# A skip bias added by POOL in SBUF for half of the row tiles, in place of TensorE's bias products

**Profile.** How to read it: one execution, slowest core, us unless ns; L and a number is a source line. 1 busy time by engine, 2 the same in 40 slices (tenths; PEclk the granted TensorE clock), 3 DMA queues, 4 the chain that set the end, 5 groups by cost and what they waited for, 6 DMA issues and landing times.

```text
span 884.9 us, 17675 instructions
## 1 busy us (share of the span) xinstructions
PE 844.1 (95%) x6415; PEld 798.1 (90%) x6415; DVE 792.9 (90%) x1852; ACT 540.9 (61%) x1152; POOL 600.7 (68%) x508
## 2 busy tenths in 40 slices
PE   0899999999999999999999999999999999999993
PEld 0799999999999999999999999999999999999983
DVE  4688889999999899899999998999999989999982
ACT  1566766666666666666666666666666666666620
POOL 4655647777677677776777777767767777677455
PEclk9999999999999999999999999999999999999997
DMA  7345555566666666676666667676677666667554
GB/s 201 138 143 193 196 161 182 171 208 186 181 199 188 189 191 183 204 196 183 196 195 198 191 185 212 192 184 203 198 189 194 188 206 193 186 206 194 142 95 51
DMA packets 74323, 161.34 MB, mean 182 GB/s; under 512 B 14057, under 2 KB 39772, under 8 KB 74236
## 3 DMA queue, kind: packets, MB, share of 16 engines
q1 hardware_dynamic: 44186, 109.74, 38.8%
q0 software_dynamic: 28352, 48.89, 24.1%
q10 hardware_dynamic: 1698, 1.58, 0.6%
HBM read 98.29 MB, written 64.30 MB: 184 GB/s over the span
## 4 chain that ended last, share of the span: by engine, by line
PE 87%; DVE 4%; issue 2%; POOL 2%; DMA 1%; ACT 1%; ACTq 0%; DVEq 0%; SPq 0%; POOLq 0%
PE ps_y L1165 20%; PE ps_y L1170 10%; PE ps_kv L1180 9%; PE ps_hT L1153 9%; PE ps_y L1172 5%; PE ps_kv L1202 5%; PE ps_kv L1185 5%; PE ps_q L1180 5%; PE ps_sums L1211 5%; PE ps_hT_edge L1125 4%; PE ps_q L1185 3%; PE ps_kv L1205 2%; PE ps_e L1143 2%; PE ps_q L1190 1%; PE ps_kv L1194 1%
## 5 line engine op out<-in xcount | busy, mean ns | idle before, releaser
L520 POOL DMA_INDIRECT x_edge<-in_x,tile_rows x196 | 205.4, 1048 | 179.6 <-PE ps_e L1143 125.9
L647 ACT ACTIVATE normed<-x_in,shift,rstd 128x256 f32<-128x256 f32 x391 | 221.5, 591 | 0.0
L1165 PE MATMUL ps_y<-w_qs_high,hT_high 128*128 128x256 f32 (+1 forms) x782 | 218.5, 302 | 0.0
L1165 PE MATMUL ps_y<-w_qs_low,hT_high 128*128 128x256 f32 (+1 forms) x782 | 202.4, 281 | 0.0
L534 POOL DMA_INDIRECT out_rows<-final,tile_rows x98 | 160.3, 1636 | 34.3 <-issue 20.7
L868 DVE TENSOR_TENSOR hT_low<-ps_hT,hT_high 128x512 fp32r<-128x512 f32 x196 | 133.7, 682 | 31.8 <-ACT hT_high L667 30.8
L1170 PE MATMUL ps_y<-w_qs_high,hT_low 128*128 128x256 f32 (+1 forms) x782 | 155.6, 280 | 0.0
L512 POOL TENSOR_TENSOR rstd<-var_eps,minus_half 128x6 f32<-128x6 f32 x98 | 133.0, 1357 | 31.0 <-DVE var_eps L890 25.9
L1165 PEld LDWEIGHTS ps_y<-w_qs_high,hT_high 128*128 128x128 f32 (+1 forms) x782 | 147.8, 189 | 0.0
L1165 PEld LDWEIGHTS ps_y<-w_qs_low,hT_high 128*128 128x128 f32 (+1 forms) x782 | 147.7, 189 | 0.0
L905 DVE TENSOR_TENSOR x_in<-ps_y,x_in 128x512 f32<-128x512 f32 x196 | 133.1, 679 | 13.5 <-PE ps_y L1172 12.0
(11 more groups left out here) (160 smaller groups left out, 1786.1 us busy)
## 6 DMA issues: line engine op xcount, KB each, us to landing
x_in<-in_x SPq DMA_DIRECT2D x97, 512.0 KB, 6.1
out_rows<-x_in SPq DMA_DIRECT2D x97, 512.0 KB, 3.1
dst_row<-dst_table SPq DMA_DIRECT2D x98, 64.0 KB, 5.2
x_edge<-in_x,tile_rows POOLq DMA_INDIRECT x196
e_in<-in_edge_attr,tile_rows POOLq DMA_INDIRECT x98
out_rows<-final,tile_rows POOLq DMA_INDIRECT x98
final<-dst_table SPq DMA_DIRECT2D x7, 56.0 KB
x_in<-in_x SPq DMA_DIRECT2D x1, 336.0 KB, 5.8
```

The costliest lines, as they stand in the source:

```text
L520: pool.indirect_dma_start(out=to, out_offset=None, in_=table[:, :], in_offset=bass.IndirectOffsetOnAxis(ap=tile_rows[:, n, k:k + 1], axis= ...
L647: done = act.activation(normed[0:p, j, :], x_in[n % XR][0:p, j, :], ACT.Relu, scale=rstd[r][0:p, 2 + j:3 + j], bias=shift[r][0:p, 2 + j:3 ...
L1165: pe.matmul(at, hT[pair][:, k, c, 0:p], w_qs[part][:, c, D:2 * D], start=c == 0 and part == 0, stop=False)
```

**Old kernel.**

- median of 3 runs: 887.73 us (886.97 to 889.43)
- profiled execution: 886.92 us, span 884.9 us
- PE busy: 844.1 us (95%)
- DVE busy: 792.9 us (90%)
- POOL busy: 600.7 us (68%)
- ACT busy: 540.9 us (61%)
- chain that ended last: PE 87%, DVE 4%, issue 2%, POOL 2%

**Computes.**

```
h = jnp.maximum(_layernorm(x, axis=-1), 0.0)
q = (h @ Wq + bq); k = (h @ Wk + bk); v = (h @ Wv + bv)   # 8 heads of 32
e = edge_attr @ We
k_j, v_j, q_i = k[src] + e, v[src] + e, q[dst]
alpha = softmax of sum(q_i * k_j) / sqrt(32) over the edges of each dst
out = segment_sum(v_j * alpha, dst)
out = out + h @ Ws + bs
return x + out
```

**Patch.** The bias `bs` is also loaded once into `bs_all`, on all partitions. For the second pair of a group POOL adds it to the rows of x in SBUF, in place, once ScalarE has read those rows for the normalisation. VectorE waits for this before its own addition for that pair. TensorE leaves out the bias product for the row tiles of the second pair, two per group.

```diff
+        bs_all = sb("bs_all", [P, D])
...
+            def add_skip_bias(n):
+
+                p, tiles = nodes(n == FULL)
+                pool.wait_ge(s_normed[1], n + 1)
+                rows = x_in[n % XR][0:p, 2:tiles, :]
+                pool.tensor_tensor(rows, rows, bs_all[0:p, :].unsqueeze(1).to_broadcast([p, tiles - 2, D]), ALU.add).then_inc(s_x_bs, 1)
...
                 if n + AHEAD - 1 < TILES:
                     rstd_of(n + AHEAD - 1)
+                if n == 0:
+                    pool.wait_ge(s_bs, 16)
+                add_skip_bias(n)
                 for m in weighed_in(n - 1):
...
+            act.dma_start(bs_all[:, :], bs[:].partition_broadcast(P)).then_inc(s_bs, 16)
...
                 dve.wait_ge(s_mm[pair], n + 1)
+                if pair:
+                    dve.wait_ge(s_x_bs, n + 1)
...
+                    in_x = pair == 1
                     for c in range(KC):
-                        pe.matmul(at, hT_low[pair][:, k, c, 0:p], w_qs[0][:, c, D:2 * D],
-                                  start=False, stop=False)
-                    done = pe.matmul(at, ones2[:, 0:p], bias2[:, 2 * D:3 * D], start=False, stop=True)
+                        done = pe.matmul(at, hT_low[pair][:, k, c, 0:p], w_qs[0][:, c, D:2 * D],
+                                         start=False, stop=in_x and c == KC - 1)
+                    if not in_x:
+                        done = pe.matmul(at, ones2[:, 0:p], bias2[:, 2 * D:3 * D], start=False, stop=True)
```

More of the change, by code:

```diff
@@ L316, in build @@
         s_y = sem2("y_pair_ready")
+        s_bs = sem("skip_bias_loaded")
+        s_x_bs = sem("x_with_skip_bias")
         s_k = sem("k_ready")
```

**After the run.** Run time went up by 3.5%.

| | before | after |
|---|---|---|
| median of 4 runs each, same chip | 887.35 us (886.28 to 889.43) | 918.13 us (917.55 to 918.97) |
| ratio, 95% interval | | 1.0351 (1.0331 to 1.0371) |
| span of the profiled execution | 884.9 us | 916.4 us |

The change costs 30.8 us. In the page after it, these lines answer to the ones in the table of before: the busy times, and the shares of the chain that ended last.

What follows compares the result with a forecast made beforehand. TensorE bounds the steady part before; POOL's loop of 8.67 us becomes the limit after. From 887.7 us, 19 us more in 86 groups and 3 us less in the first 12 give 904 us, range 883 to 925.

Steps and rivals of the forecast that it cites:

- the new limit: POOL's loop per group, forecast at 8.67 us, above TensorE's 8.21 and the old 8.45, so TensorE waits.
- The forecast growth of 16 us: Whole kernel: 19 us more in 86 groups, 3 us less in about 12, from 887.7 to 904 us.
- the price of POOL's add: POOL's 128x512 add per group: estimated at 1.2 us, between VectorE's 0.68 and POOL's six-column 1.36.
- POOL's loop: POOL's work per group: 7.34 us before, plus 0.13 of gap and 1.2 of add, 8.67 us.
- The gap of 0.13 us: POOL, 444.73 + 1.01 to 445.87: taken as the gap that comes with the new add.
- an estimate of 1.12 us: POOL's add by the skill's figure scaled to 512 columns; with it the sum would be 897 us.
- The first twelve groups: Groups before the scatters start: TensorE's gain stands there, 12 x 0.24 = 3 us less.
- TensorE's saving: Two of four bias products dropped per group, 0.12 us each: 0.24 us per group, 23 us over 98.
- The way to the other side: Add near 0.68 us, POOL's loop 8.15, TensorE stays the limit, saves 23 us: 865 us; chance of faster 0.18.

**Why the prediction was right in direction and too small.**

**The forecast and its range.** The prediction was 904 us, range 883 to 925, slower by far the likeliest; 918.1 us was measured. It named POOL's list (three gathers, the power `rstd`, the new add, the scatter) as the new limit, and that is so: POOL and "issue" went from 4% to 62% of the chain that ended last, and in most groups its first gather starts 0.3 us after the scatter instead of waiting up to 1.4 us for TensorE. The forecast growth of 16 us was about half of the measured 30.8. That the measured time lies in the range owes to the range's width: no term of the sum stood for the second half.

**The main cause.** The loss has two parts. First, POOL's list, 7.3 us of 8.4 before, grew past TensorE's. With a power over six columns, as long as the add, in its place and the same waits, the kernel took 897.8 us; with neither POOL's add nor TensorE's two bias products it took 870.7. So the longer list costs 27 us, and eats the 15.6 us that TensorE's removed products bring. Second, POOL's add holds the VectorE operations with two inputs in SBUF that meet it until it ends. The subtraction before the exponential (`expd`) went from 0.28 to 1.57 us in the mean, a scan of the softmax (`seg_sum`) from 0.47 to 1.32, the shift of the layer norm from 0.15 to 0.33, and VectorE's busy time from 793 to 848 us. With the power, POOL's list isn't shorter (2.73 us with `rstd`, against 2.67), yet these durations are back to those of before and the kernel is 20 us faster than the 918.1 of the change. In sum: -15.6 + 27 + 20 = 31 us. The middle term is the power's price with VectorE's wait for it (39 us in 55 waits in that run), and the three are steps from one run to the next, so another order of steps could divide the sum otherwise.

**The step that failed** is the one that took the price of POOL's add for its length alone: POOL's loop of 8.67 us against TensorE's 8.21, with the engines meeting only at semaphores. It had no term for the add's effect on VectorE, which the runs put at 20 us. VectorE was busy 94 of 100 us in the steady stretch, and the holding adds 0.6 us per group (55 us over 98 groups), about two thirds of it to the softmax pieces in three groups of every seven. Where VectorE is late, TensorE waits for the low part of the edge rows: 30 us in 31 waits between 130 and 780 us, where the kernel before has none. POOL waits for the variances, 16.0 us in 32 waits, and 0.6 us in one with the power. By the starts of `rstd`, groups without a softmax piece take 8.46 to 8.61 us in the mean, near POOL's own 8.48; those with one take 8.91 to 9.16, against 8.52 to 8.65 with the power.

The Trainium skill (SBUF — State Buffer, Who interferes with whom) says that a VectorE instruction with two SBUF inputs contends with a GpSimd instruction that reads SBUF, and that the one that comes second is blocked, not slowed. The trace agrees with the blocking for the add: a 0.15 us shift that came 0.21 us after it took 1.09 us and ended within 0.03 us of the add's end. It agrees on the exempt ones too: the addition with one PSUM input stayed at 0.68 us. For the power, which reads SBUF as well, it does not: `expd` came 0.87 us after a power of 1.55 us had begun and took its 0.29 us, unblocked. There the measurement decides: not every GpSimd operation that reads SBUF holds VectorE throughout.

**POOL's loop.** Estimated at 7.34 + 0.13 + 1.2 = 8.67 us, it measured 8.48. The add itself took 1.28 us, a little above the estimate of 1.2. The gap of 0.13 us between the last gather and `rstd` was counted twice, once inside the 7.34 and once for the add, and after the change it is there neither time: `rstd` starts 0.03 us after the last gather's record and the add right at the end of `rstd`. In the kernel before, the variances were ready only 0.09 us before that `rstd`, so the 0.13 us was a wait for them. So the length alone was priced a few us too high (904 against the 897.8 of the power), and this hid part of the missing term. The Trainium skill (GPSIMD Engine Reference, Elementwise side-by-side cycle accounting) gives 4497 ns for an add of 2048 columns, which scaled to 512 led to an estimate of 1.12 us; the trace has 1.28, and 1.03 where both inputs are the same tile.

**The first twelve groups.** The prediction had 3 us of gain there, since no scatter runs yet and POOL has room. There was a loss: the fourteenth `rstd` starts at 132.56 us, against 125.82 before and 126.12 with the power. Before it five VectorE operations are held, for 4.6 us in all, and five groups are late by as much each, compared with the run with the power (the first, at 47.00 us, is held 0.9 us, and its group is 0.9 us longer). Room on POOL doesn't help against the holding, which strikes VectorE. Another 1.5 us go in the group after the second of them. There TensorE had just waited 2.2 us and the granted clock was 0.62 from 68 to 72 us, against 1.00 with the power; what this cost alone was not tested. Of the 20 us between add and power, 6.4 lie ahead of this `rstd` and 12.2 in the 70 groups behind it.

**TensorE's saving.** 0.12 us per product and 98 x 0.24 = 23 us were forecast as what the products are worth; 15.6 us were measured with them gone and nothing added. The 0.12 us holds (a bias product still advances TensorE by 0.12 us on average), but the group shortens by 0.16 us, from 8.44 to 8.27, as TensorE and its weight loads now wait for VectorE (5.1 us in 17 waits between 130 and 780 us, 0.6 us in one before). The way to the other side, 865 us, would not have been reached even with an add that costs nothing.

**The wait that was added to VectorE** costs nothing to speak of beside the add: with the add sent to another tile and no wait, at the same 1.28 us, the kernel took 916.2 us.

What stays open: how the 20 us of holding divide between the shift and the softmax pieces. All of the 12.2 us in the 70 groups lie in the groups with a softmax piece. The shift is held in the two groups just ahead of these, which grow no longer by it, but VectorE may come to the softmax pieces later for it. Moving the pieces behind the add left 918.8 us: the shift was then held longer (0.49 us in the mean), ScalarE waited up to 2.2 us for `expd`, and TensorE up to 2.1 us for VectorE. After such a wait the granted clock fell, to 0.98 in the mean, and the rounds of seven groups in which it fell took about 1.2 us more than those in which it did not.

**What to carry to other kernels.**

Before work goes to POOL, add up its list for one group, shortest gaps included, and compare it with the group time, not with its busy share: 68% busy had room for 1.1 us here, and the add needs 1.28 us. Then look through VectorE's list for operations whose tensor inputs both lie in SBUF. Here POOL's add held those that met it until its own end, up to 2.1 us for an operation of 0.28, so a nearly full VectorE pays for work that isn't its own. A second operation of the same length that hardly touches SBUF is a good test for which of the two it is.

**What the runs showed of the hardware that was not expected.**

The hold begins before the record of POOL's add. `expd` starts at 464.65, in the middle of `rstd`'s power (463.78 to 465.33), and is held until 466.75, the end of the add that follows. With the second power in place of the add the same meeting goes unheld:

```profile
451.11 1.55 POOL L519 TENSOR_TENSOR rstd<-var_eps,minus_half 128x6 f32<-128x6 f32 x1
...
451.98 0.29 DVE L983 TENSOR_TENSOR expd<-alphaT,seg_max 56x128 f32<-56x128 f32 x1
...
452.66 1.31 POOL L527 TENSOR_TENSOR spent<-twos,minus_half 128x6 f32<-128x6 f32 x1
```

In both, `expd` comes 0.87 us after the start of `rstd`, and within 0.02 us so in ten cases with the add (`expd` 2.08 to 2.10 us each) and nine with the power (0.28 to 0.29). So the power itself doesn't hold VectorE in its later part, and with the add queued behind it `expd` is held from 0.68 us before the add's own record starts: about 2 us of holding from a 1.28 us add. But the start of the hold isn't at a fixed distance from the add. A scan with two SBUF inputs that starts 0.27 us before the add's record, nearer than `expd`, keeps its 0.41 us in 13 of 13 cases:

```profile
413.02 0.41 DVE L984 TENSOR_TENSOR_SCAN run_max<-keep,expd 56x128 f32<-56x128 f32 x1
...
413.29 1.29 POOL L523 TENSOR_TENSOR x_in<-x_in,bs_all 128x512 f32<-128x512 f32 x1
```

The `rstd` that meets these `expd` takes 1.53 to 1.56 us instead of 1.36, with the add and with the second power alike. What sets the start of the hold stays open.

Not only operations with two SBUF tensors are held. `keep` has one such input and a constant; with TensorE's products put back beside the add it took 1.38 us in the mean, against 0.20 in the kernel before:

```profile
L973 DVE TENSOR_SCALAR keep<-brk 56x129 f32<-56x129 f32 x14 | 19.3, 1380 | 0.0
```

A POOL add of 128x512 elements takes 1.28 us with two different inputs, whether it works in place on x or on another tile, and 1.03 us where both inputs are the same tile.
